# An attention loop in steps of 512 score columns instead of 1024, and three weight-quantising units behind each head instead of two

## The chip, the cores and the metric

The program runs on all 8 cores of one Trainium2 chip. Each core computes one of the 8 sequences of the batch with its own copy of the weights; nothing is exchanged between cores. The metric is the device time of the slowest core in microseconds (us).

## The reference

One transformer layer over x of 2048 tokens by 2048 features (a core's share), with causal attention of 16 heads of 128 features and a feed-forward part whose activations are rounded to 8 bits and whose weights are rounded to -1, 0 or 1 times one scale.

```python
Q = (X @ Wq.T + bq).reshape(B, S, H, d_head) * scale
K = (X @ Wk.T + bk).reshape(B, S, H, d_head) * scale
V = (X @ Wv.T + bv).reshape(B, S, H, d_head)
scores = jnp.where(causal, einsum('bqhd,bkhd->bhqk', Q, K), -inf)
out = einsum('bhqk,bkhd->bqhd', softmax(scores), V).reshape(B, S, D)
attn = out @ Wo.T + bo

h = square(relu(bitlinear(x, w_up)))        # w_up: 4096 x 2048
ffn = bitlinear(h, w_down)                  # w_down: 2048 x 4096

x = x + layernorm(attn(layernorm(x)))
x = x + layernorm(ffn(layernorm(x)))
```

## The kernel before

The program is written as one instruction list per engine (`Prog`, line 34): `p.op` appends an instruction to an engine's list, and `p.wait` appends a wait of that engine for a semaphore value. An engine works through its list in order, so whatever stands behind a wait waits too. ST, SV and SA are the semaphores that TensorE (PE), VectorE (DVE) and ScalarE (ACT) raise. A wait for a value that the same engine has already waited for is left out. `p.sig` on DVE or ACT is a drain and a no-op that raises the semaphore; the profile shows it as line 91.

The stages are, in order:

- Lines 209 to 318: layernorm of x, its transposed copy `y1_fm`, and the sums of |w| that give the rounding thresholds of the feed-forward weights.
- Lines 412 to 710, four groups of four heads: K projection (16 blocks of 16 matmuls on line 434, evicted by ACT on line 440), V projection (line 472, evicted by DVE), norms of K (line 504), then for each of the four heads the Q projection and the attention. A group starts with PE waits for every ACT and DVE signal so far (lines 413 and 414).
- Lines 712 to 714: the units of weight quantising that are left, then a barrier of all engines (line 729).
- Lines 731 to 837: output projection, layernorm, first residual sum. Lines 844 to 1245: the feed-forward part in four blocks of 512 tokens.

**A head.** The Q projection takes four blocks of 16 matmuls (line 558). DVE evicts each one and squares it (lines 569 and 573), and PE sums the squares (line 584). From the norms of Q and K comes a bound `negC` (ACT, lines 603 to 610), the bias of the exp. Then four query blocks `qb` of 512 queries follow. Block qb needs 4(qb+1) chunks of 128 keys, so 4, 8, 12 and 16, which makes 40 chunks a head. The last 4 chunks of each block lie on the diagonal and are multiplied with a mask.

**A step u** is two chunks: two score matmuls into a half of the PSUM tile `psA` (lines 631 and 635), one exp of 1024 columns by ACT from there into `p_t` (line 644), on the diagonal two mask multiplications of 512 columns by DVE (line 654), then four matmuls: twice with a matrix of ones, which sums the denominators (lines 665 and 668), and twice with V (lines 671 and 676). There are 20 steps a head. In PE's list they stand as scores u, wait for exp u (and mask u), the four matmuls of u, scores u+1. At the end of a query block ACT computes 1/sum as exp(-ln(sum)) (lines 687 and 690), DVE multiplies (line 698), and a DMA of the POOL queue stores the result (line 703). The first scores of the next block wait for this reciprocal.

**A unit of weight quantising** (`wq_emit_load`, `wq_emit_quant`, lines 350 to 401) is one load of 1 MB on the POOL queue, three DVE instructions over 2048 columns (lines 381, 383, 386), and four stores on the POOL queue (lines 393 or 397). There are 64 units. They are put into the lists as load, quantise, load, quantise, so the load of a unit stands in the POOL list behind the stores of the unit before. Three units stand ahead of the Q projection of each group (line 535), two behind each head (line 707), and the rest in a loop at the end (line 712).

Of the kernel before, what the change touches and what calls it, by code (L numbers as in the profile page):

```python
# [8 lines left out]
ALU = mybir.AluOpType  # L9
ACT = mybir.ActivationFunctionType  # L10
AX = mybir.AxisListType.X

S = 2048
# [8 lines left out]
NQB = 4  # L22
# [71 lines left out]
def build_core():  # L94
# [12 lines left out]
    out = nc.dram_tensor("out", [S, D], F32, kind="ExternalOutput").ap()  # L107
# [11 lines left out]
    p = Prog(es, nc)  # L119
    ST, SV, SA = (p.sem(s) for s in ("s_t", "s_v", "s_a"))  # L120
# [29 lines left out]
    PSA = es.enter_context(nc.psum_tensor("psA", [128, 2048], F32))  # L150
    PSB = es.enter_context(nc.psum_tensor("psB", [128, 2048], F32))
    PS = [None, None, None, None] + [PSB[:, i * 512:(i + 1) * 512] for i in range(4)]
    S2 = [PSA[:, 0:1024], PSA[:, 1024:2048]]

    for nm, t in (("bq", bq_s), ("bk", bk_s), ("bv", bv_s)):
        p.op("gpsimd", lambda e, nm=nm, t=t: e.dma_start(
            out=t[:], in_=b_in[nm].rearrange("(h e) -> e h", e=128),
# [52 lines left out]
    for i in range(NT):  # L210
        if i >= 2:
# [3 lines left out]
            out=xt[i % 2][:], in_=x_in[i * 128:(i + 1) * 128, :]), f"xl{i % 2}"))  # L215
# [17 lines left out]
        def sapply(e):  # L233
# [11 lines left out]
            out=y1t[i % 2][:], in_=xt[i % 2][:], func=ACT.Identity,  # L245
# [4 lines left out]
            out=y1_fm[:].rearrange("p (c s) -> p c s", s=S)[:, :, i * 128:(i + 1) * 128],  # L250
            in_=y1t[i % 2][:].rearrange("p (c f) -> p c f", f=128)), f"p1tr{i % 2}")
# [4 lines left out]
            out=x_sp[i * 128:(i + 1) * 128, :], in_=xt[i % 2][:]), f"xsp{i % 2}"))  # L256
# [77 lines left out]
    p_t = [sbuf(f"pt{i}", [128, 1024], BF16, ph2) for i in range(2)]  # L334
# [70 lines left out]
    exp_done, mask_done, pv_mm = {}, {}, {}  # L405
# [5 lines left out]
    hq = 0  # L411
    for grp in range(NG):
# [12 lines left out]
        for comb in range(16):  # L425
            hl, r = divmod(comb, NQB)
# [115 lines left out]
        for hl in range(4):  # L542
# [69 lines left out]
                e.drain()  # L612
            p.op("scalar", scap)

            for qb in range(NQB):
                nk = 4 * (qb + 1)
                ns = nk // 2
                qpar = hq % 2
                ns_prev = 2 * ((hq - 1) % NQB + 1) if hq >= 1 else 0
                qsl = qh_t[hpar][:, qb * 512:(qb + 1) * 512]  # L620
                for u in range(ns):
                    sb = u % 2
                    if u >= 2:
                        p.wait("tensor", SA, exp_done[(hq, u - 2)])
                    elif hq >= 1 and ns_prev - 2 + sb >= 0:
                        p.wait("tensor", SA, exp_done[(hq - 1, ns_prev - 2 + sb)])
                    if u == 0 and hq >= 1:
                        p.wait("tensor", SA, a_rec[hq - 1])
                    if u == 0 and hq >= 2:
                        p.wait("tensor", SV, o_evac[hq - 2])  # L630
                    p.op("tensor", lambda e, sb=sb, hl=hl, u=u, qsl=qsl: e.matmul(  # L631
                        S2[sb][:, 0:512],
                        kg[:, hl * S + (2 * u) * 128: hl * S + (2 * u + 1) * 128],
                        qsl, start=True, stop=True))
                    t_smm = p.op("tensor", lambda e, sb=sb, hl=hl, u=u, qsl=qsl: e.matmul(  # L635
                        S2[sb][:, 512:1024],
                        kg[:, hl * S + (2 * u + 1) * 128: hl * S + (2 * u + 2) * 128],
                        qsl, start=True, stop=True), inc=ST)
                    p.wait("scalar", ST, t_smm)
                    if u >= 2:  # L640
                        p.wait("scalar", ST, pv_mm[(hq, u - 2)])
                    elif hq >= 1 and (hq - 1, ns_prev - 2 + sb) in pv_mm:
                        p.wait("scalar", ST, pv_mm[(hq - 1, ns_prev - 2 + sb)])
                    exp_done[(hq, u)] = p.op("scalar", lambda e, sb=sb: e.activation(  # L644
                        out=p_t[sb][:], in_=S2[sb][:, 0:1024], func=ACT.Exp,
                        bias=negC[:], scale=1.0), inc=SA)
                    diag = (2 * u + 1) >= nk - 4
                    if diag:
                        p.wait("vector", SA, exp_done[(hq, u)])
                        for half in range(2):  # L650
                            kc = 2 * u + half
                            if kc >= nk - 4:
                                m = kc - 4 * qb
                                p.op("vector", lambda e, sb=sb, m=m, half=half: e.tensor_tensor(  # L654
                                    out=p_t[sb][:, half * 512:(half + 1) * 512],
                                    in0=p_t[sb][:, half * 512:(half + 1) * 512],
                                    in1=strip[:, 384 - 128 * m: 896 - 128 * m],
                                    op=ALU.mult))
                        mask_done[(hq, u)] = p.sig("vector", SV)
                    p.wait("tensor", SA, exp_done[(hq, u)])  # L660
                    if diag:
                        p.wait("tensor", SV, mask_done[(hq, u)])
                    if u == 0 and qb == 0:
                        p.wait("tensor", SV, cap_v)
                    p.op("tensor", lambda e, sb=sb, u=u: e.matmul(  # L665
                        PS[5][:, :], ones_bf[:, :], p_t[sb][:, 0:512],
                        start=(u == 0), stop=False))
                    p.op("tensor", lambda e, sb=sb, u=u, ns=ns: e.matmul(
                        PS[5][:, :], ones_bf[:, :], p_t[sb][:, 512:1024],
                        start=False, stop=(u == ns - 1)))  # L670
                    p.op("tensor", lambda e, sb=sb, u=u, qpar=qpar, hl=hl: e.matmul(  # L671
                        PS[6 + qpar][:, :],
                        vg[:, (2 * u) * 512 + hl * 128: (2 * u) * 512 + (hl + 1) * 128],
                        p_t[sb][:, 0:512], start=(u == 0), stop=False))
                    pv_mm[(hq, u)] = p.op("tensor",
                        lambda e, sb=sb, u=u, qpar=qpar, hl=hl, ns=ns: e.matmul(  # L676
                            PS[6 + qpar][:, :],
                            vg[:, (2 * u + 1) * 512 + hl * 128: (2 * u + 1) * 512 + (hl + 1) * 128],
                            p_t[sb][:, 512:1024], start=False, stop=(u == ns - 1)),
                        inc=ST)  # L680

                p.wait("scalar", ST, pv_mm[(hq, ns - 1)])
                if hq >= 2:
                    p.wait("scalar", SV, o_evac[hq - 2])

                def srec(e, qpar=qpar):
                    e.activation(out=rcp_t[qpar][:], in_=PS[5][:, :], func=ACT.Ln,
                                 bias=e35_t[:], scale=1.0)
                    e.drain()
                    e.activation(out=rcp_t[qpar][:], in_=rcp_t[qpar][:], func=ACT.Exp,  # L690
                                 bias=0.0, scale=-1.0)
                    e.drain()
                p.op("scalar", srec)
                a_rec.append(p.sig("scalar", SA))
# [12 lines left out]
            for _ in range(2):  # L707
                wq_emit_load(1)
                wq_emit_quant(1)
        q_proj_last[grp] = last_qproj[0]  # L710
# [579 lines left out]
```

How the kernel before makes its waits and increments, by code:

```python
    def wait(self, eng, s, val=None):  # L54
        if isinstance(s, tuple):
            s, val = s
        h, n = self.sems[self.sem(s)]
        if val is None:
            val = n
        assert val <= n, f"wait on future: {s} {val} > {n}"
        if val <= 0:
            return
        if self.last_wait[eng].get(s, 0) >= val:
            return
        self.last_wait[eng][s] = val
        self.ops[eng].append(lambda e, h=h, v=val: e.wait_ge(h, v))
# [1 line left out]
    def op(self, eng, fn, inc=None, k=1):  # L68
        if inc is None:
            self.ops[eng].append(fn)
            return None
        h, _ = self.sems[self.sem(inc)]
        self.sems[inc][1] += k
        tgt = self.sems[inc][1]
        self.ops[eng].append(lambda e, fn=fn, h=h, k=k: fn(e).then_inc(h, k))
        return tgt
```

## Time and profile before

| | us |
|---|---|
| median of 2 runs (6261.99 and 6272.3) | 6267.15 |
| the profiled execution, slowest core | 6197.9 |
| its span from the first to the last instruction (core 3) | 6196.4 |
| spans of the other cores | 6103.6 to 6189.5 |
| TensorE busy, of the span | 2891.6 (47%) |
| VectorE busy | 1890.8 (31%) |
| ScalarE busy | 824.1 (13%) |
| granted TensorE clock, mean of core 3 | 0.764 |

The profiled execution is one execution, 69 us below the median. All durations below come from it. The granted clock is a share of 2.4 GHz; at any moment it is 0.5 or 1, and a mean between them says how much of a stretch ran at which. An engine's idle time is named with what ended it. The attention and the projections lie between 632 and 3824 us of the span, the last units of quantising from 3824 to 4129, the output projection up to 4487, and the feed-forward part after that.

### The profile page before, as it was taken

What the parts mean: (1) busy time and instruction counts of PE and PEld (TensorE: products, weight loads), DVE (VectorE), ACT (ScalarE), POOL (GpSimd) and SP (SyncE); (2) the same over time, 40 slices, a digit from 0 to 9 for tenths busy, and PEclk for the clock granted to TensorE, in tenths of its full rate; (3) what the DMA queues carried; (4) which work ended last, traced back from release to release, by engine and by line L of the source; (5) the groups of instructions that cost most, each with busy time, mean ns of one, the idle gap of its engine ahead of it and who ended that gap; (6) DMA issues with size and microseconds to landing.
All of it is one profiled execution on the core that took longest, in us unless ns stands there. A gap on an engine that the chain in (4) does not pass through costs nothing.

```text
span 6196.4 us, 34317 instructions; the slowest of 8 cores (6103.6 to 6196.4 us)
## 1 busy us (share of the span) xinstructions
PE 2891.6 (47%) x10388; PEld 1096.3 (18%) x10388; DVE 1890.8 (31%) x2752; ACT 824.1 (13%) x929; POOL 380.3 (6%) x716
## 2 busy tenths in 40 slices
PE   0000454445545456444564443028756476377266
PEld 0000211112211122111221111003222132133122
DVE  1145031110221112122121121334464363562662
ACT  1100001221011120111201111000012011111120
POOL 0001110001100001000010000110000000000000
PEclk9999967767667777778776666558778787688687
DMA  6676420001200002110020102331144433343343
GB/s 93 103 233 214 88 58 24 25 24 37 54 24 27 24 24 48 35 37 24 24 34 27 37 31 95 112 139 48 63 132 102 139 106 95 119 113 102 120 113 101
DMA packets 358601, 472.13 MB, mean 76 GB/s; under 512 B 161553, under 2 KB 317201, under 8 KB 337681
## 3 DMA queue, kind: packets, MB, share of 16 engines
q0 software_dynamic: 69136, 251.74, 14.4%
q1 hardware_dynamic: 289282, 218.19, 13.0%
q8 instruction: 86, 1.41, 0.1%
q14 instruction: 97, 0.79, 0.0%
HBM read 385.92 MB, written 83.89 MB: 76 GB/s over the span
## 4 chain that ended last, share of the span: by engine, by line
PE 39%; DVE 17%; DMA 16%; ACT 13%; issue 6%; DVEq 4%; POOL 3%; SPq 2%; ACTq 0%; POOLq 0%
PE psB L1045 6%; ACT pt L644 6%; PE psB L1171 5%; PE psB L434 4%; PE psB L472 4%; PE psB L558 4%; DMA wqch<-wdnt 3%; DMA xt<-x 3%; DMA wqch<-wupt 3%; PE psB L788 3%; PE psB L665 2%; DVE tq_bf L386 2%; PE psB L504 2%; DMA qfm_ar<-qtile 2%; PE psA L631 2%
## 5 line engine op out<-in xcount | busy, mean ns | idle before, releaser
L1045 PE MATMUL psB<-wsl_f,qfm_ar 128*128 128x512 bf16 x2048 | 479.3, 399 | 431.8 <-DMA qfm_ar<-qtile 431.8
L1171 PE MATMUL psB<-wsl_f,qfm_ar 128*128 128x512 bf16 x2048 | 506.8, 414 | 265.2 <-DMA qfm_ar<-qtile 220.0
L644 ACT ACTIVATE pt<-psA,negC 128x1024 bf16<-128x1024 f32 x320 | 356.5, 1114 | 716.4 <-PE psA L635 714.2
L665 PE MATMUL psB<-pt,ones_bf 128*128 128x512 bf16 x320 | 150.2, 469 | 586.7 <-DVEq L91 325.9
L654 DVE TENSOR_TENSOR pt<-pt,strip 128x512 bf16<-128x512 bf16 x256 | 97.5, 422 | 1006.0 <-ACT pt L644 1006.0
L558 PE MATMUL psB<-y_fm,wsl 128*128 128x512 bf16 x1024 | 278.7, 434 | 134.9 <-DVEq L91 134.9
L1045 PEld LDWEIGHTS psB<-wsl_f,qfm_ar 128*128 128x128 bf16 x2048 | 207.3, 102 | 703.8 <-issue 486.1
L1171 PEld LDWEIGHTS psB<-wsl_f,qfm_ar 128*128 128x128 bf16 x2048 | 212.6, 105 | 559.4 <-issue 359.0
L788 PE MATMUL psB<-wo_bf,y_fm 128*128 128x512 bf16 x1024 | 271.8, 434 | 60.2 <-DVEq L91 55.0
L434 PE MATMUL psB<-y_fm,wsl 128*128 128x512 bf16 x1024 | 229.7, 388 | 139.0 <-DVEq L91 84.2
L295 PE MATMUL psB<-smallA,ones_f 128*1 128x4 f32 x2 | 0.2, 166 | 628.6 <-DVEq L91 628.6
L584 PE MATMUL psB<-sq_t,ones_f 128*128 128x512 f32 x128 | 89.6, 789 | 409.9 <-DVEq L91 409.9
L472 PE MATMUL psB<-wsl,y_fm 128*128 128x512 bf16 x1024 | 229.5, 388 | 0.0
L631 PE MATMUL psA<-qh,kg 128*128 128x512 bf16 x320 | 164.5, 514 | 84.2 <-ACTq L91 84.2
L603 ACT ACTIVATE negC<-tinyB 128x1 f32<-128x1 f32 x16 | 3.2, 203 | 1474.6 <-DVEq L91 1474.6
L504 PE MATMUL psB<-sq_t,ones_f 128*128 128x512 f32 x128 | 127.1, 1095 | 146.8 <-DVEq L91 146.8
L1184 DVE TENSOR_SCALAR h2q<-psB,f 128x512 f32<-128x512 f32 x64 | 48.0, 751 | 425.6 <-PE psB L1171 422.2
L665 PEld LDWEIGHTS psB<-pt,ones_bf 128*128 128x128 bf16 x320 | 31.8, 99 | 810.5 <-issue 810.5
L558 PEld LDWEIGHTS psB<-y_fm,wsl 128*128 128x128 bf16 x1024 | 113.8, 111 | 327.6 <-issue 248.1
L635 PE MATMUL psA<-qh,kg 128*128 128x512 bf16 x320 | 167.5, 523 | 0.0
L676 PE MATMUL psB<-pt,vg 128*128 128x512 bf16 x320 | 160.4, 501 | 0.0
L671 PE MATMUL psB<-pt,vg 128*128 128x512 bf16 x320 | 158.2, 494 | 0.0
(159 smaller groups left out, 3331.9 us busy)
## 6 DMA issues: line engine op xcount, KB each, us to landing
wsl_f<-tup_sp SPq DMA_DIRECT2D x512, 128.0 KB, 2.6
wsl_f<-tdn_sp SPq DMA_DIRECT2D x512, 128.0 KB, 2.8
wch<-wupt POOLq DMA_DIRECT2D x16, 2048.0 KB, 8.9
wch<-wdnt POOLq DMA_DIRECT2D x32, 1024.0 KB, 6.5
wqch<-wupt POOLq DMA_DIRECT2D x32, 1024.0 KB, 5.6
wqch<-wdnt POOLq DMA_DIRECT2D x32, 1024.0 KB, 5.9
xt<-x SPq DMA_DIRECT2D x16, 1024.0 KB, 12.3
tup_sp<-tq_bf POOLq DMA_DIRECT2D x128, 128.0 KB, 2.1
```

What stands on the lines that cost most here:

```text
L434: t_mm = p.op("tensor", lambda e, par=par, c=c, hl=hl, r=r, wsl=wsl: e.matmul(PS[par][:, :], wsl[:, c * 512 + hl * 128: c * 512 + (hl + 1) ...
L472: t_mm = p.op("tensor", lambda e, par=par, c=c, t=t, wsl=wsl: e.matmul(PS[par][:, :], y1_fm[:, c * S + t * 128: c * S + (t + 1) * 128], ws ...
L504: t_nk = p.op("tensor", lambda e: e.matmul(PS[6][:, :], ones_f[:, :], sq_t[:], start=True, stop=True), inc=ST)
L558: t_qmm = p.op("tensor", lambda e, c=c, hl=hl, r4=r4, wsl=wsl: e.matmul(PS[4][:, :], wsl[:, c * 512 + hl * 128: c * 512 + (hl + 1) * 128], ...
L631: p.op("tensor", lambda e, sb=sb, hl=hl, u=u, qsl=qsl: e.matmul(S2[sb][:, 0:512], kg[:, hl * S + (2 * u) * 128: hl * S + (2 * u + 1) * 128 ...
L635: t_smm = p.op("tensor", lambda e, sb=sb, hl=hl, u=u, qsl=qsl: e.matmul(S2[sb][:, 512:1024], kg[:, hl * S + (2 * u + 1) * 128: hl * S + (2 ...
L644: exp_done[(hq, u)] = p.op("scalar", lambda e, sb=sb: e.activation(out=p_t[sb][:], in_=S2[sb][:, 0:1024], func=ACT.Exp, bias=negC[:], scal ...
L665: p.op("tensor", lambda e, sb=sb, u=u: e.matmul(PS[5][:, :], ones_bf[:, :], p_t[sb][:, 0:512], start=(u == 0), stop=False))
L676: lambda e, sb=sb, u=u, qpar=qpar, hl=hl, ns=ns: e.matmul(PS[6 + qpar][:, :], vg[:, (2 * u + 1) * 512 + hl * 128: (2 * u + 1) * 512 + (hl ...
L788: t_mm = p.op("tensor", lambda e, par=par, c=c, i=i, r=r: e.matmul(PS[par][:, :], o_full[:, c * S + i * 128: c * S + (i + 1) * 128], wo_bf ...
L1045: t_mm = p.op("tensor", lambda e, par=par, c=c, t=t, j=j: e.matmul(PS[par][:, :], q1fm[:, c * 512 + t * 128: c * 512 + (t + 1) * 128], wsl ...
L1171: t_mm = p.op("tensor", lambda e, par=par, c=c, t=t, s=s: e.matmul(PS[par][:, :], q2fm[:, c * 512 + t * 128: c * 512 + (t + 1) * 128], wsl ...
```

## The change

A step of the attention loop is one chunk of 128 keys instead of two. The two halves of `psA` become four slots `S4` of 512 columns, and `p_t` is used as four slots as well. One score matmul, one exp of 512 columns, one mask multiplication on the diagonal with a signal of its own, one matmul with the ones and one with V make a step, and there are 40 steps a head. The waits follow the slots: a slot is used again after four steps. Apart from that, three units of weight quantising follow each head instead of two. The diff, its core:

```diff
+    S4 = [PSA[:, j * 512:(j + 1) * 512] for j in range(4)]
...
+            def p4(j):
+                return p_t[j // 2][:, (j % 2) * 512:(j % 2 + 1) * 512]
+
...
-                for u in range(ns):
-                    sb = u % 2
-                    if u >= 2:
-                        p.wait("tensor", SA, exp_done[(hq, u - 2)])
...
+                for k in range(nk):
+                    sl = k % 4
+                    if k >= 4:
+                        p.wait("tensor", SA, exp_done[(hq, k - 4)])
+                    elif hq >= 1:
+                        p.wait("tensor", SA, exp_done[(hq - 1, nk_prev - 4 + k)])
+                    if k == 0 and hq >= 1:
                         p.wait("tensor", SA, a_rec[hq - 1])
...
-                    p.op("tensor", ...matmul(S2[sb][:, 0:512], ...))
-                    t_smm = p.op("tensor", ...matmul(S2[sb][:, 512:1024], ...
+                    t_smm = p.op("tensor", lambda e, sl=sl, hl=hl, k=k, qsl=qsl: e.matmul(
+                        S4[sl][:, :],
+                        kg[:, hl * S + k * 128: hl * S + (k + 1) * 128],
                         qsl, start=True, stop=True), inc=ST)
                     p.wait("scalar", ST, t_smm)
...
-                        out=p_t[sb][:], in_=S2[sb][:, 0:1024], func=ACT.Exp,
+                    exp_done[(hq, k)] = p.op("scalar", lambda e, sl=sl: e.activation(
+                        out=p4(sl), in_=S4[sl][:, :], func=ACT.Exp,
                         bias=negC[:], scale=1.0), inc=SA)
-                    diag = (2 * u + 1) >= nk - 4
+                    diag = k >= nk - 4
                     if diag:
...
+                        m = k - 4 * qb
+                        p.wait("vector", SA, exp_done[(hq, k)])
+                        p.op("vector", lambda e, sl=sl, m=m: e.tensor_tensor(
+                            out=p4(sl), in0=p4(sl),
+                            in1=strip[:, 384 - 128 * m: 896 - 128 * m],
+                            op=ALU.mult))
+                        mask_done[(hq, k)] = p.sig("vector", SV)
+                    p.wait("tensor", SA, exp_done[(hq, k)])
                     if diag:
+                        p.wait("tensor", SV, mask_done[(hq, k)])
...
+                    p.op("tensor", lambda e, sl=sl, k=k, nk=nk: e.matmul(
+                        PS[5][:, :], ones_bf[:, :], p4(sl),
+                        start=(k == 0), stop=(k == nk - 1)))
+                    pv_mm[(hq, k)] = p.op("tensor",
+                        lambda e, sl=sl, k=k, qpar=qpar, hl=hl, nk=nk: e.matmul(
                             PS[6 + qpar][:, :],
+                            vg[:, k * 512 + hl * 128: k * 512 + (hl + 1) * 128],
+                            p4(sl), start=(k == 0), stop=(k == nk - 1)),
                         inc=ST)
...
-            for _ in range(2):
+            for _ in range(3):
                 wq_emit_load(1)
                 wq_emit_quant(1)
```

## Rows read from the trace of the kernel before

**Rows 1.** The page: span, chain by engine, groups with busy, mean, idle.

```profile
span 6196.4 us, 34317 instructions; the slowest of 8 cores (6103.6 to 6196.4 us)
...
PE 39%; DVE 17%; DMA 16%; ACT 13%; issue 6%; DVEq 4%; POOL 3%; SPq 2%; ACTq 0%; POOLq 0%
...
L644 ACT ACTIVATE pt<-psA,negC 128x1024 bf16<-128x1024 f32 x320 | 356.5, 1114 | 716.4 <-PE psA L635 714.2
...
L654 DVE TENSOR_TENSOR pt<-pt,strip 128x512 bf16<-128x512 bf16 x256 | 97.5, 422 | 1006.0 <-ACT pt L644 1006.0
```

**Rows 2.** Timeline (start, us, engine, line), third head, an off-diagonal step.

```profile
1239.61 1.11 ACT L644 ACTIVATE pt<-psA,negC 128x1024 bf16<-128x1024 f32 x1 [2.96 <-PE psA L635]
...
1240.87 0.58 PE L665 MATMUL psB<-pt,ones_bf 128*128 128x512 bf16 x1 [1.36 <-ACT pt L644]
...
1241.25 0.63 PE L668 MATMUL psB<-pt,ones_bf 128*128 128x512 bf16 x1
...
1242.95 0.63 PE L635 MATMUL psA<-qh,kg 128*128 128x512 bf16 x1
1243.68 1.11 ACT L644 ACTIVATE pt<-psA,negC 128x1024 bf16<-128x1024 f32 x1 [2.96 <-PE psA L635]
```

**Rows 3.** Timeline at the higher clock, third head, and ACT's alone, fourth head.

```profile
1298.47 0.38 PE L635 MATMUL psA<-qh,kg 128*128 128x512 bf16 x1
1298.94 1.11 ACT L644 ACTIVATE pt<-psA,negC 128x1024 bf16<-128x1024 f32 x1 [1.70 <-PE psA L635]
...
1427.85 1.11 ACT L644 ACTIVATE pt<-psA,negC 128x1024 bf16<-128x1024 f32 x1 [2.96 <-PE psA L635]
1430.66 1.11 ACT L644 ACTIVATE pt<-psA,negC 128x1024 bf16<-128x1024 f32 x1 [1.70 <-PE psA L635]
```

**Rows 4.** 16 head stretches: length, busy by engine, clock, DMA share, GB/s.

```profile
1742.40:1829.61 87.21, 47.40 (x120) 12.91 (x121) 8.17 (x19) 26.23 (x27) 1.62 (x3) 0.61 0.01 5
...
2807.59:2885.74 78.15, 38.34 (x120) 11.42 (x121) 8.17 (x19) 26.23 (x26) 1.62 (x3) 0.78 0.01 5
...
sum 1307.15, PE 667.62 PEld 191.10 DVE 130.69 ACT 419.72 POOL 25.89; mean PE 41.73 PEld 11.94 DVE 8.17 ACT 26.23 POOL 1.62
```

**Rows 5.** Timeline, third head: a diagonal step and the end of its query block.

```profile
1247.46 1.11 ACT L644 ACTIVATE pt<-psA,negC 128x1024 bf16<-128x1024 f32 x1 [2.66 <-PE psA L635]
1248.68 0.76 DVE L654 TENSOR_TENSOR pt<-pt,strip 128x512 bf16<-128x512 bf16 x2 [3.02 <-ACT pt L644]
...
1249.66 0.59 PE L665 MATMUL psB<-pt,ones_bf 128*128 128x512 bf16 x1 [2.30 <-DVEq L91]
...
1250.89 0.63 PE L676 MATMUL psB<-pt,vg 128*128 128x512 bf16 x1
1251.63 0.69 ACT L687 ACTIVATE rcp<-psB,e_t 128x512 f32<-128x512 f32 x1 [3.05 <-PE psB L676]
...
1253.26 0.59 PE L631 MATMUL psA<-qh,kg 128*128 128x512 bf16 x1 [1.73 <-ACTq L91]
```

**Rows 6.** Groups of ACT by form: two others that write 512 columns.

```profile
L440 ACT ACTIVATE kg<-psB,bk_s,sc_qk 128x512 bf16<-128x512 f32 x64 | 49.8, 778 | 611.3 <-PE psB L434 611.3
...
L690 ACT ACTIVATE rcp<-rcp 128x512 f32<-128x512 f32 x64 | 40.3, 629 | 4.7 <-issue 0.3
```

**Rows 7.** Chain in order of time (unit loads), and the group of line 434.

```profile
1034.50 5.51 DMA wqch<-wupt
1047.75 5.48 DMA wqch<-wupt
...
3823.62 6.37 DMA wqch<-wdnt
...
4115.45 6.17 DMA wqch<-wdnt
...
L434 PE MATMUL psB<-y_fm,wsl 128*128 128x512 bf16 x1024 | 229.7, 388 | 139.0 <-DVEq L91 84.2 <-DMA wsl<-wkt 54.8
```

More of the change, by code:

```diff
@@ L613, in build_core @@
             p.op("scalar", scap)
+            def p4(j):
+                return p_t[j // 2][:, (j % 2) * 512:(j % 2 + 1) * 512]
             for qb in range(NQB):
                 nk = 4 * (qb + 1)
-                ns = nk // 2
                 qpar = hq % 2
-                ns_prev = 2 * ((hq - 1) % NQB + 1) if hq >= 1 else 0
+                nk_prev = 4 * ((hq - 1) % NQB + 1) if hq >= 1 else 0
                 qsl = qh_t[hpar][:, qb * 512:(qb + 1) * 512]
-                for u in range(ns):
-                    sb = u % 2
-                    if u >= 2:
-                        p.wait("tensor", SA, exp_done[(hq, u - 2)])
-                    elif hq >= 1 and ns_prev - 2 + sb >= 0:
-                        p.wait("tensor", SA, exp_done[(hq - 1, ns_prev - 2 + sb)])
-                    if u == 0 and hq >= 1:
+                for k in range(nk):
[5 more added lines that the diff above has]
+                    if k == 0 and hq >= 1:
@@ L628, in build_core @@
                         p.wait("tensor", SA, a_rec[hq - 1])
-                    if u == 0 and hq >= 2:
+                    if k == 0 and hq >= 2:
                         p.wait("tensor", SV, o_evac[hq - 2])
[L631 to L637, printed above, removed]
+                    t_smm = p.op("tensor", lambda e, sl=sl, hl=hl, k=k, qsl=qsl: e.matmul(
+                        S4[sl][:, :],
+                        kg[:, hl * S + k * 128: hl * S + (k + 1) * 128],
@@ L638, in build_core @@
                         qsl, start=True, stop=True), inc=ST)
                     p.wait("scalar", ST, t_smm)
[L640 to L644, printed above, removed]
-                        out=p_t[sb][:], in_=S2[sb][:, 0:1024], func=ACT.Exp,
+                    if k >= 4:
+                        p.wait("scalar", ST, pv_mm[(hq, k - 4)])
+                    elif hq >= 1 and (hq - 1, nk_prev - 4 + k) in pv_mm:
+                        p.wait("scalar", ST, pv_mm[(hq - 1, nk_prev - 4 + k)])
@@ L646, in build_core @@
+                    exp_done[(hq, k)] = p.op("scalar", lambda e, sl=sl: e.activation(
+                        out=p4(sl), in_=S4[sl][:, :], func=ACT.Exp,
                         bias=negC[:], scale=1.0), inc=SA)
-                    diag = (2 * u + 1) >= nk - 4
+                    diag = k >= nk - 4
                     if diag:
[L649 to L659, printed above, removed]
@@ L660, in build_core @@
-                    p.wait("tensor", SA, exp_done[(hq, u)])
+                        m = k - 4 * qb
[6 more added lines that the diff above has]
+                    p.wait("tensor", SA, exp_done[(hq, k)])
@@ L661, in build_core @@
                     if diag:
-                        p.wait("tensor", SV, mask_done[(hq, u)])
-                    if u == 0 and qb == 0:
+                        p.wait("tensor", SV, mask_done[(hq, k)])
+                    if k == 0 and qb == 0:
                         p.wait("tensor", SV, cap_v)
[L665 to L676, printed above, removed]
+                    p.op("tensor", lambda e, sl=sl, k=k, nk=nk: e.matmul(
+                        PS[5][:, :], ones_bf[:, :], p4(sl),
+                        start=(k == 0), stop=(k == nk - 1)))
@@ L677, in build_core @@
+                    pv_mm[(hq, k)] = p.op("tensor",
+                        lambda e, sl=sl, k=k, qpar=qpar, hl=hl, nk=nk: e.matmul(
                             PS[6 + qpar][:, :],
-                            vg[:, (2 * u + 1) * 512 + hl * 128: (2 * u + 1) * 512 + (hl + 1) * 128],
-                            p_t[sb][:, 512:1024], start=False, stop=(u == ns - 1)),
+                            vg[:, k * 512 + hl * 128: k * 512 + (hl + 1) * 128],
+                            p4(sl), start=(k == 0), stop=(k == nk - 1)),
@@ L680, in build_core @@
                         inc=ST)
-                p.wait("scalar", ST, pv_mm[(hq, ns - 1)])
+                p.wait("scalar", ST, pv_mm[(hq, nk - 1)])
                 if hq >= 2:
```

## The prediction

> **What bounds the kernel now.** I read the page first. The span is 6196.4 us and TensorE is busy in 47% of it, so no engine is at its limit. The chain that ended last goes from engine to engine: PE 39%, DVE 17%, DMA 16%, ACT 13%. The exp on line 644 is busy for 356.5 us, but ACT idles 716.4 us ahead of it, 714.2 of them for the scores [rows 1]. Work that waits in turn is priced by its hops, so I went to the places that the diff touches: the loop over the scores, and the quantising of the FFN weights between heads.
>
> For the loop I took the timeline of one head. PE issues the scores of step u (lines 631 and 635), then waits for the exp of the same u, then issues the two sums and the two PV matmuls, then the next scores. Nothing of step u+1 stands ahead of the wait for step u, so PE and ACT never work at the same time here. A whole off-diagonal step at the 1.2 GHz clock is 1243.68 - 1239.61 = 4.07 us: exp 1.114, 0.146 from its end to the first sum, 0.38 to the second matmul, 4 x 0.427 to the sixth, 0.73 from the start of the last score matmul to the next exp [rows 2].
>
> The same step takes 2.81 us (1427.85 to 1430.66) where the clock is at 2.4 GHz: ACT then idles 1.70 us instead of 2.96, a last score matmul starts 0.47 us ahead of its exp, and what is left of the step, 2.81 - 1.114 - 0.146 - 0.47, is five distances of 0.216 us between matmuls [rows 3]. So the clock matters as much as any count here. The stretches view, one stretch a head from its first exp to its fourth Ln, gives 1307.15 us in sum, 81.70 a head. The granted clock lies between 0.61 (87.21 us) and 0.78 (78.15 us) [rows 4]; it goes back and forth between 1.2 and 2.4 GHz inside each head.
>
> **The loop: counts.** The loop goes from 20 steps of 1024 columns a head to 40 steps of 512. The matmuls stay 6 for 1024 columns. What doubles is a round: exp start, exp to PE, PE to exp, and on the diagonal ACT to DVE and DVE to PE. The order of waits is the old one: scores k, wait for exp k, sum k, PV k, scores k+1. The four slots S4 would allow scores k+1 to be issued early, but the program order does not use them, so nothing is overlapped that was not before.
>
> **The exp.** 1024 columns take 1114 ns. No exp of 512 is in the trace; the nearest is the Ln on line 687, also 512 columns from PSUM with a bias tile, at 0.69 us [rows 5]. I take 0.687, between the ends 0.629 (line 690, from SBUF) and 0.778 (line 440, with a scale tile) [rows 6]. So two halves cost 1.374 instead of 1.114. At 640 exps the ends are -37 and +58 us.
>
> **A step of 512 at 1.2 GHz.** Off the diagonal: 0.687 + 0.146 + 0.38 (sum to PV) + 0.427 (PV to scores) + 0.73 = 2.37 us [rows 2]. On the diagonal the before kernel has 2.20 us from exp start to the first sum: 1.114, 0.106, two masks in 0.76, 0.22 (1247.46, 1248.68, 1249.66) [rows 5]. With one mask of 0.422 [rows 1] that is 0.687 + 0.106 + 0.422 + 0.22 = 1.435, and the step 1.435 + 0.38 + 0.427 + 0.73 = 2.97. At the end of a query block: 1.435 + 0.38 + 0.74 (last PV start to Ln) + 1.63 (Ln to next scores) + 0.68 (one matmul of 0.59 and 0.09 to ACT) = 4.87 [rows 5]. To the fourth Ln of a head: 1.435 + 0.38 + 0.74 = 2.56.
>
> **A head, all at 1.2 GHz.** There are 24 off-diagonal steps, 12 diagonal ones that have a successor in their block, 3 block ends and the last one: 24 x 2.37 + 12 x 2.97 + 3 x 4.87 + 2.56 = 109.7 us. The same sum for the kernel before is 12 x 4.07 + 4 x 5.02 + 3 x 6.91 + 4.17 = 93.8 (5.02 = 2.20 + 0.38 + 4 x 0.427 + 0.73, in the same way 6.91 and 4.17), and the trace has 81.7: it owes 12.1 us a head to its stretches at 2.4 GHz. The straight line through the two heads of rows 4 gives 93 us at a clock of 0.50, so the sum is sound.
>
> **The clock.** This is the choice that decides the size. Between each two query blocks the clock falls back to 1.2 GHz. Inside a head it rises again only behind a run of six matmuls at 1.2 GHz, 6 x 0.427 = 2.56 us without a gap: the exp at 1427.85 still stands behind such a run, its wait is 2.96 us, and the next wait is 1.70 [rows 3]. The changed loop has no such run: after every third matmul, 1.28 us, PE waits 1.1 us off the diagonal and 1.7 us on it. At 2.4 GHz the run would be 0.65 us and PE would do still less between its waits, so I see nothing that lifts the clock and nothing that holds it. I take 1.2 GHz for the whole of every head: 16 x (109.7 - 81.7) = **+448 us**. If the mix of clocks stayed as it is, the cost is that of the rounds alone: 0.67 for an off-diagonal pair (2 x 2.37 - 4.07; at 2.4 GHz 2 x 1.735 - 2.81 = 0.66), 0.92 for a diagonal pair and 1.36 for a head's last, so 12 x 0.665 + 7 x 0.92 + 1.36 = 15.8 a head, +253 us.
>
> The Trainium skill, page "TensorE: Matmul & The Clock Gate", section "A second HAM failure mode: psum-queue depth-cycling", tells of a kernel whose engine idles shortly between groups of matmuls and whose clock swings between the two levels for it. The clocks in rows 4 agree for the kernel before. Taken for the changed kernel too it speaks for the mix and +253 us rather than +448.
>
> **The quantising units.** There are 64 units. Three a group stand ahead of the Q projection, unchanged; behind each head there are now three instead of two. Before, 22 units come after the last head; now 64 - 12 - 45 = 7. So 15 units move from the tail to the ends of 15 heads. In the tail nothing runs beside them, and a unit costs (4115.45 - 3823.62)/21 = 13.9 us. Behind a head the pitch from load to load is 13.25 us at 1034.50 [rows 7]; the other pairs lie between 13.1 and 14.6, mean 13.5. A unit is a load, then DVE, then the stores, and the next load is issued on the POOL queue behind those stores, so nothing is prefetched and three units take three pitches.
>
> What covers them? Only the first 16 matmuls of the next head's Q projection, about 7 us, and those lie under the first unit already. The eviction on line 569 stands behind the units on DVE, PE's norm matmul waits for it, and the head for that. Between groups the K projection is evicted by ACT and could run beside the units, but PE waits on line 414 for every DVE signal; the trace charges 84.2 us of the idle time ahead of line 434 to it [rows 7]. So the third unit is paid in full: 15 x (13.5 - 13.9) = **-6 us**. Its five POOL issues (one load, four stores) are behind the head's o_sp store, and what follows them on POOL, the V weights, waits for the K projection anyway; the SP queue is not passed. If all 15 were covered they would give back 15 x 13.9 = 208 us.
>
> **The sum.** 448 - 6 = +442 us. The profiled execution took 6197.9 us, so 6640 by its own measure. The median of the runs shown is 69 us above it; I put the same difference on the median: 6267 + 442 = 6709, and say **6705 us**, +7%.
>
> **The rivals.**
> A. The clock keeps its mix. For it: the old gap of 1.5 us is longer than the new of 1.1, and fast stretches survive several old gaps. Against: no run of six matmuls is left to raise it. 253 - 6 = +247 us, 6445 on the profiled execution, 6514 on the median.
> B. The moved units are covered. For it: DVE is idle through most of a head. Against: they stand between two heads in every queue, and line 414. 448 - 208 = +240, 6507.
> C. The other side, not slower: shorter gaps hold TensorE at 2.4 GHz through the whole attention. A step would be 0.833 + 0.216 + 0.216 + 0.47 = 1.735 off and 1.435 + 0.902 = 2.34 on the diagonal, a block end 4.24, the last 2.14: 24 x 1.735 + 12 x 2.34 + 3 x 4.24 + 2.14 = 84.6 us a head, 16 x 2.9 - 6 = +40 us, 6307, within 2%. It decides once a head takes under 81.7 + 131/16 = 89.9 us, that is with four fifths of the way from 109.7 to 84.6 covered. Against it: the clock falls at each block end now, and those gaps stay. For it only that gaps inside a block shrink. The Trainium skill, same page, section "HAM oscillation — how this bites in real kernels", puts the loss of the clock down to long waits between bursts of matmuls, and by that rule alone C and its +40 us would be likelier; but rows 2 show 1.2 GHz at gaps of 1.5 us, with no long wait near, so the trace bears it out only for the block ends, and I leave C at 0.04.
>
> **How the numbers follow.** Forecast 0.66, A 0.20, B 0.04, C 0.04, the rest (something between the clocks, or a cost I do not see) 0.06. The bounds of the exp put the forecast at 6672 to 6767, and by the profiled execution's own measure it is 6640, so its own range is 6640 to 6770. To leave out no more than 2 in 10 the range has to reach down to A: 6490 to 6775. A measurement here tells 2% from no change, 125 us. The forecast, A and B are all beyond that: slower 0.93, same 0.05, faster 0.02.
>
> **What would show it.** Line for the exp: x640 at about 687 ns; if it is 0.63 or 0.78, that term moves. A timeline in a head: steps of 2.37 and 2.97 us. Granted clock over the 16 head stretches near 0.50 and 110 us each; 0.65 to 0.75 and about 97 us would be A, 0.9 and more C. Gaps between heads longer by 13 us, and 7 units (about 97 us) between the last head and the output projection instead of 22 (306 us); if the gaps grow by much less, B. The forecast is wrong above all if runs of three matmuls are enough to raise the clock.

## The result

| | before | after |
|---|---|---|
| median | 6205.08 us (10 runs, 6173.99 to 6272.3) | 6661.55 us (11 runs, 6632.02 to 6728.5) |
| profiled execution | 6197.9 us | 6640.1 us |
| its span (slowest core) | 6196.4 us (core 3) | 6638.6 us (core 1) |
| granted clock, mean of the slowest core | 0.764 | 0.705 |

The ratio is 1.075, 95% interval 1.070 to 1.081. The change makes the kernel slower by 7.5%, 456 us between the medians and 442 us between the profiled executions.

The page of the changed kernel (line 643 is its exp, 650 the mask, 634, 660 and 664 the score, sum and PV matmul):

```profile
span 6638.6 us, 35789 instructions; the slowest of 8 cores (6547.1 to 6638.6 us)
...
PEclk9999955555755556755556655555878868788688
...
PE 40%; DVE 17%; DMA 15%; ACT 13%; issue 6%; DVEq 4%; POOL 2%; SPq 2%; ACTq 1%; POOLq 0%
...
L643 ACT ACTIVATE pt<-psA,negC 128x512 bf16<-128x512 f32 x640 | 440.8, 689 | 1133.7 <-PE psA L634 1131.7
L650 DVE TENSOR_TENSOR pt<-pt,strip 128x512 bf16<-128x512 bf16 x256 | 109.0, 426 | 1474.1 <-ACT pt L643 1474.1
```

The heads lie in the sixth to the 27th digit of the clock row, which are mostly 5, half speed; the 6 and 7 among them are the K and V projections. The exp is called 640 times. It is busy for 84 us more than in [rows 1], but ACT's idle time ahead of it has grown by 417 us, from 716.4 to 1133.7, nearly all of it spent waiting for the score matmul. So ACT's own work is the smaller part of the loss; the larger part is time in which ACT waits, for the hops between the engines and for matmuls that run at the lower clock.

A timeline of two off-diagonal steps, from exp to exp, the counterpart of [rows 2] (PE's and ACT's rows; weight loads left out):

```profile
1380.61 0.69 ACT L643 ACTIVATE pt<-psA,negC 128x512 bf16<-128x512 f32 x1 [1.68 <-PE psA L634]
...
1381.44 0.58 PE L660 MATMUL psB<-pt,ones_bf 128*128 128x512 bf16 x1 [0.93 <-ACT pt L643]
...
1381.82 0.63 PE L664 MATMUL psB<-pt,vg 128*128 128x512 bf16 x1
...
1382.25 0.63 PE L634 MATMUL psA<-qh,kg 128*128 128x512 bf16 x1
1382.98 0.69 ACT L643 ACTIVATE pt<-psA,negC 128x512 bf16<-128x512 f32 x1 [1.68 <-PE psA L634]
...
1385.34 0.69 ACT L643 ACTIVATE pt<-psA,negC 128x512 bf16<-128x512 f32 x1 [1.68 <-PE psA L634]
```

A step of 512 columns takes 2.37 us, so two of them 4.73 where one step of 1024 took 4.07 at this clock and 2.81 at the higher one. And here it is 1.2 GHz in every step: the matmuls follow each other after 0.38 and 0.43 us all through the head (0.22 us where the clock is 2.4 GHz).

The stretches of the heads (first exp to fourth Ln: length, busy by engine, clock, DMA share, GB/s), the counterpart of [rows 4]:

```profile
1932.34:2042.40 110.06, 57.68 (x120) 11.38 (x121) 8.89 (x19) 31.50 (x47) 1.62 (x3) 0.50 0.01 4
2110.18:2219.96 109.78, 57.67 (x120) 11.39 (x121) 8.89 (x19) 31.50 (x46) 1.62 (x3) 0.50 0.01 4
...
sum 1759.97, PE 922.22 PEld 181.01 DVE 142.16 ACT 504.00 POOL 25.91; mean PE 57.64 PEld 11.31 DVE 8.88 ACT 31.50 POOL 1.62
```

All 16 heads take 109.8 to 110.4 us, and all 16 have a granted clock of 0.50, where the heads before had 0.61 to 0.78. The span divides like this (the slowest core of each):

| part | before | after | difference |
|---|---|---|---|
| up to the first exp | 950.9 | 952.4 | +1.5 |
| 16 head stretches | 1307.2 | 1760.0 | +452.8 |
| 12 gaps between heads of a group | 675.2 (56.3 each) | 818.6 (68.2 each) | +143.4 |
| 3 gaps between groups | 886.9 | 951.4 | +64.5 |
| last Ln to the first matmul of the output projection | 322.5 | 114.9 | -207.6 |
| from there to the end | 2053.7 | 2041.3 | -12.4 |
| sum | 6196.4 | 6638.6 | +442.2 |

One of the gaps between groups (332.9 us) is 24 us longer on this core than the other two (309.3 and 309.1); core 3 of the same execution has 309.0 there. With it, what the moved units cost in the gaps and what they give back behind the last head add up to +0.3 us (143.4 + 64.5 - 207.6), without it to some -23 us. Either way the head stretches hold the whole loss.

### The profile page after: what moved, and what is told of

The parts are those of the page before. It is cut to its first block, busy times and chain, and to the rows that moved or that the text cites. A ratio compares the mean times of both kernels' runs of the same rounds, so it can differ in the third digit from the quotient of the medians.

```text
span 6638.6 us, 35789 instructions; the slowest of 8 cores (6547.1 to 6638.6 us)
## 1 busy us (share of the span) xinstructions
PE 3149.7 (47%) x10388; PEld 1087.2 (16%) x10388; DVE 1902.2 (29%) x2752; ACT 908.4 (14%) x1249; POOL 380.3 (6%) x716
## 3 DMA queue, kind: packets, MB, share of 16 engines
q0 software_dynamic: 69136, 251.74, 13.5%
## 4 chain that ended last, share of the span: by engine, by line
PE 40%; DVE 17%; DMA 15%; ACT 13%; issue 6%; DVEq 4%; POOL 2%; SPq 2%; ACTq 1%; POOLq 0%
ACT pt L643 7%; PE psB L660 6%; PE psB L1033 6%; PE psB L1159 5%; PE psA L634 4%; PE psB L664 4%; PE psB L435 4%; PE psB L473 4%; PE psB L559 3%; DMA xt<-x 3%; DMA wqch<-wdnt 3%; PE psB L776 2%; DMA wqch<-wupt 2%; DVE tq_bf L387 2%; PE psB L505 2%
## 5 line engine op out<-in xcount | busy, mean ns | idle before, releaser
L660 PE MATMUL psB<-pt,ones_bf 128*128 128x512 bf16 x640 | 373.3, 583 | 790.3 <-DVEq L91 431.9
L643 ACT ACTIVATE pt<-psA,negC 128x512 bf16<-128x512 f32 x640 | 440.8, 689 | 1133.7 <-PE psA L634 1131.7
L634 PE MATMUL psA<-qh,kg 128*128 128x512 bf16 x640 | 397.7, 621 | 83.9 <-ACTq L91 83.9
L664 PE MATMUL psB<-pt,vg 128*128 128x512 bf16 x640 | 404.0, 631 | 0.0
L660 PEld LDWEIGHTS psB<-pt,ones_bf 128*128 128x128 bf16 x640 | 66.8, 104 | 1329.9 <-issue 1329.9
L473 PE MATMUL psB<-wsl,y_fm 128*128 128x512 bf16 x1024 | 243.2, 405 | 0.0
L559 PEld LDWEIGHTS psB<-y_fm,wsl 128*128 128x128 bf16 x1024 | 112.6, 110 | 324.2 <-issue 243.3
L691 POOL DMA_DIRECT2D o_sp<-otb x64 | 34.5, 540 | 2194.1 <-DVEq L91 2194.1
L435 PEld LDWEIGHTS psB<-y_fm,wsl 128*128 128x128 bf16 x1024 | 104.9, 103 | 317.5 <-issue 232.0
```

What stands on the lines that cost most here:

```text
L435: t_mm = p.op("tensor", lambda e, par=par, c=c, hl=hl, r=r, wsl=wsl: e.matmul(PS[par][:, :], wsl[:, c * 512 + hl * 128: c * 512 + (hl + 1) ...
L473: t_mm = p.op("tensor", lambda e, par=par, c=c, t=t, wsl=wsl: e.matmul(PS[par][:, :], y1_fm[:, c * S + t * 128: c * S + (t + 1) * 128], ws ...
L559: t_qmm = p.op("tensor", lambda e, c=c, hl=hl, r4=r4, wsl=wsl: e.matmul(PS[4][:, :], wsl[:, c * 512 + hl * 128: c * 512 + (hl + 1) * 128], ...
L634: t_smm = p.op("tensor", lambda e, sl=sl, hl=hl, k=k, qsl=qsl: e.matmul(S4[sl][:, :], kg[:, hl * S + k * 128: hl * S + (k + 1) * 128], qsl ...
L643: exp_done[(hq, k)] = p.op("scalar", lambda e, sl=sl: e.activation(out=p4(sl), in_=S4[sl][:, :], func=ACT.Exp, bias=negC[:], scale=1.0), i ...
L660: p.op("tensor", lambda e, sl=sl, k=k, nk=nk: e.matmul(PS[5][:, :], ones_bf[:, :], p4(sl), start=(k == 0), stop=(k == nk - 1)))
```

## The experiments

The theory going in: the loss is 28.3 us a head, of which about 16 are the doubled rounds of waits and about 12 the clock, which falls because PE's runs are three matmuls long and no longer six; the moved units are neutral. The rivals: the units do part of the work; the clock follows PE's idle share or the number of exps, not the run; and the narrow step would pay if the order of the instructions were right.

### The loop alone, the units alone

`loop_only` is the changed kernel with

```diff
-            for _ in range(3):
+            for _ in range(2):
                 wq_emit_load(1)
                 wq_emit_quant(1)
```

> The changed loop alone: 40 steps of 512 columns a head, but two units behind each head as in the kernel before. My theory: the whole loss is the loop's, 16 x 28.3 = +450 us (110 us a head at a granted clock of 0.50), and the third unit behind a head is worth nothing either way, so this kernel is at about 1.073 of the kernel before, as the full change is, within 10 us. Rival: the third unit does part of the work (it is covered, and hides a larger loss of the loop): then this kernel is slower than the full change by up to 200 us, about 1.105.

`units_only` is the kernel before with the same line changed the other way, from 2 to 3.

> The loop of the kernel before, and three units behind each head instead of two. My theory: 15 units leave the tail (13.9 us each) and are paid at 15 heads' ends (12 to 13.5 us each), so the ratio is 0.995 to 1.003. Rival (the moved units are covered): -208 us, ratio 0.967. The gaps between heads would say which: from 56 to 68 us, or unchanged.

The loop alone gave a ratio of 1.072 (1.069 to 1.076), the units alone 0.9997 (0.997 to 1.002). Stretches of two heads of the loop alone, and after it of the units alone:

```profile
1856.37:1966.42 110.05, 57.72 (x120) 11.41 (x121) 8.89 (x19) 31.43 (x47) 1.62 (x3) 0.50 0.01 4
2023.65:2133.42 109.77, 57.71 (x120) 11.43 (x121) 8.89 (x19) 31.43 (x46) 1.62 (x3) 0.50 0.01 4
```

```profile
1795.49:1882.82 87.33, 47.52 (x120) 12.92 (x121) 8.16 (x19) 26.23 (x27) 1.62 (x3) 0.61 0.01 5
1953.54:2032.94 79.40, 39.59 (x119) 11.68 (x120) 8.16 (x19) 26.23 (x26) 1.62 (x3) 0.77 0.01 5
```

The loop alone has the heads of the full change (110 us at 0.50) with the gap of the kernel before: 2023.65 - 1966.42 = 57.2 us. The units alone have the heads of the kernel before (82.2 us in the mean) with the wider gap: 1953.54 - 1882.82 = 70.7 us, 69.9 in the mean of 12. So the two parts are independent, the third unit behind a head is paid in full where it stands, and the tail gives the same amount back. Between groups too: PE's idle time ahead of the K projection, put down to DVE's signals, is 126.4 us in 3 places where [rows 7] has 84.2, 14 us each.

```profile
L434 PE MATMUL psB<-y_fm,wsl 128*128 128x512 bf16 x1024 | 230.6, 389 | 181.2 <-DVEq L91 126.4 <-DMA wsl<-wkt 54.9
```

### Is it the number of exps?

`exp_split` is the kernel before with the exp in two halves and nothing else:

```diff
+                    p.op("scalar", ...activation(out=p_t[sb][:, 0:512],
+                        in_=S2[sb][:, 0:512], func=ACT.Exp, ...))
-                        out=p_t[sb][:], in_=S2[sb][:, 0:1024], func=ACT.Exp,
+                        out=p_t[sb][:, 512:1024], in_=S2[sb][:, 512:1024], func=ACT.Exp,
```

> The kernel before with one edit: the exp of 1024 columns becomes two of 512, both behind both score matmuls, and PE still waits for the second. PE keeps its runs of six matmuls; ACT pays the fixed part of an exp twice. Theory that the clock goes by the length of the run: the clock stays between 0.6 and 0.8 in the heads, and the cost is 320 x (2 x 0.689 - 1.114) = +84 us or a little less where two instructions overlap, ratio about 1.013. Rival, that the clock goes by how much PE idles or by the number of exps: the clock falls to 0.50 in the heads, and the cost is 16 x (93.8 + 5.3 - 81.7) = +278 us, ratio about 1.045.

The ratio is 1.005 (1.002 to 1.009), and the heads keep their clock, 0.65 to 0.81. The stretches below begin at the second exp of a head, 0.59 us after the first, so a head is 83.7 us long in the mean and not 83.1:

```profile
1768.00:1848.24 80.24, 37.97 (x119) 11.43 (x120) 8.16 (x19) 28.69 (x46) 1.62 (x3) 0.79 0.01 5
1903.87:1984.66 80.79, 38.52 (x119) 11.44 (x120) 8.16 (x19) 28.69 (x46) 1.62 (x3) 0.77 0.02 5
...
sum 1329.29, PE 651.07 PEld 188.49 DVE 130.65 ACT 459.01 POOL 25.88; mean PE 40.69 PEld 11.78 DVE 8.17 ACT 28.69 POOL 1.62
```

So 640 exps of 512 columns do not lower the clock as long as PE has its runs of six, although PE now waits longer ahead of each run. The cost is also less than half of the 84 us written down:

```profile
1240.22 0.69 ACT L644 ACTIVATE pt<-psA,negC 128x512 bf16<-128x512 f32 x1 [3.90 <-PE psA L635]
1240.81 0.68 ACT L647 ACTIVATE pt<-psA,negC 128x512 bf16<-128x512 f32 x1
```

The second exp starts 0.59 us after the first, 0.10 before its end. Back to back, a pair ends 0.59 + 0.68 = 1.27 us after its start instead of 1.114, so 0.16 more, and 320 x 0.16 = 50 us; the heads measured some 32 us more in sum (1329.29 + 16 x 0.59 against 1307.15), at a clock that happened to be somewhat higher. In the changed loop each exp stands alone behind a wait, and the overlap is lost.

### Is it the run?

`run_of_six` and `run_of_five` are the changed kernel with three or two more matmuls a step. They write a PSUM bank that is free during the attention, and nobody reads them.

```diff
+                    for _x in range(3):    # run_of_five: range(2)
+                        p.op("tensor", lambda e, sl=sl: e.matmul(
+                            PS[4][:, :], ones_bf[:, :], p4(sl), start=True, stop=True))
                     p.op("tensor", lambda e, sl=sl, k=k, nk=nk: e.matmul(
                         PS[5][:, :], ones_bf[:, :], p4(sl),
```

> The changed kernel with three more matmuls a step (ones with the fresh exp tile, into a PSUM bank that nobody reads then), ahead of the sum: PE has runs of six again, between the same waits. The extra results are not used. Theory that a run of six raises the clock: the clock in the heads goes up to about 0.7, a fast step is 0.687 + 0.146 + 5 x 0.216 + 0.47 = 2.38 us, just as long as the step with three matmuls at 1.2 GHz, and a head takes about 135 us. Rival, that the waits in every step hold the clock down whatever runs between them: 0.50 and 109.7 + 40 x 1.28 = 161 us a head.

> The changed kernel with two more matmuls a step instead of three (ones with the fresh exp tile into a PSUM bank that nobody reads then; the extra results are not used), so runs of five, 2.13 us at 1.2 GHz, between the same waits. It asks whether the length of the run decides, or merely more matmuls. If the length decides and five are too few, the clock in the heads is 0.50 and a head takes 109.9 + 40 x 0.85 = 144 us, longer than the 141 us measured with six. If more matmuls simply raise the clock step by step, it lies between 0.50 and 0.67 and a head takes about 125 us.

Stretches of two heads with six, then with five:

```profile
2023.79:2165.69 141.90, 89.52 (x241) 25.91 (x242) 8.89 (x19) 31.48 (x47) 1.62 (x3) 0.67 0.01 3
2235.18:2379.26 144.08, 91.98 (x241) 26.30 (x242) 8.88 (x19) 31.48 (x46) 1.62 (x3) 0.65 0.01 3
...
sum 2253.93, PE 1416.29 PEld 410.76 DVE 142.17 ACT 503.67 POOL 25.89; mean PE 88.52 PEld 25.67 DVE 8.89 ACT 31.48 POOL 1.62
```

```profile
2075.49:2219.67 144.18, 91.86 (x200) 23.28 (x201) 8.88 (x19) 31.43 (x46) 1.62 (x3) 0.50 0.01 3
2291.09:2434.98 143.89, 91.85 (x200) 23.29 (x201) 8.88 (x19) 31.43 (x47) 1.62 (x3) 0.50 0.01 3
...
sum 2305.75, PE 1469.02 PEld 371.04 DVE 142.04 ACT 502.87 POOL 25.89; mean PE 91.81 PEld 23.19 DVE 8.88 ACT 31.43 POOL 1.62
```

With five matmuls between the same waits all 16 heads stay at 0.50 and take 144.1 us, which is the number written down for that case. With six the clock is 0.64 to 0.82 and a head takes 140.9 us: 40 matmuls more and 3 us less. The forecast for six was 135; there are stretches of six steps and more in which the clock stays at 1.2 GHz although the runs are six long. So a run of six raises the clock sometimes, and with the waits of the old order shorter runs never did, in any of the 16 heads of the four kernels that have them (three a run in the changed kernel, loop_only and units_under, five in run_of_five). Nor does PE's share of busy time put the kernels in order: PE was busy for 51% of a head before (667.62 of 1307.15 us), at a clock of 0.61 to 0.78, and for 64% in run_of_five (1469.02 of 2305.75 us), at 0.50. Whether it needs six matmuls or only that time was not tried, and what decides in which of the steps it rises is open. The kernel itself ends at a ratio of 1.145 (1.140 to 1.149) with six; with five there is a single run, of 7250.8 us, so what is said of five rests on the 16 heads of that run.

### Is it the order?

`scores_ahead` is the changed kernel with the scores of step k+1 in PE's list ahead of the wait for exp k. The same instructions, in another order; the waits for the reciprocal and for the bank of the PV sum move from the scores to the matmuls that need them.

```diff
-                for k in range(nk):
-                    <scores k, exp k, mask k>; wait exp k; <sum k, PV k>
+            for j in range(LA):                  # LA = 1
+                emit_scores(j)                   # scores j, exp j, mask j
+            for i in range(40):                  # through all query blocks of the head
+                if i + LA < 40:
+                    emit_scores(i + LA)
+                wait exp i; <sum i, PV i>
```

> The changed kernel with the scores of step k+1 put ahead of PE's wait for exp k (the order that four slots allow), nothing else. My theory: the rounds are paid because nothing is overlapped; with one step ahead a step takes what ACT takes, about 0.69 + 0.15 to 0.3, so 0.85 to 1.0 us off the diagonal if PE keeps up (3 x 0.427 = 1.28 at 1.2 GHz, 0.65 at 2.4), and PE's runs close up and raise the clock. A head takes 45 to 60 us instead of 110, the ratio to the kernel before is 0.86 to 0.92. Rival: PE is bound by its own waits and the clock stays at 1.2 GHz, then a step is at least 1.4 us and a head 65 to 75 us, ratio about 0.95 to 0.98.

The ratio is 0.904 (0.896 to 0.911). Stretches of two heads, and a piece of the timeline:

```profile
1654.50:1700.02 45.52, 32.35 (x120) 9.38 (x121) 8.88 (x19) 30.96 (x46) 1.62 (x3) 0.96 0.03 10
1770.87:1816.15 45.28, 33.13 (x120) 9.33 (x121) 8.88 (x19) 31.21 (x46) 1.62 (x3) 0.96 0.03 9
...
sum 733.69, PE 531.90 PEld 150.03 DVE 142.08 ACT 498.31 POOL 25.89; mean PE 33.24 PEld 9.38 DVE 8.88 ACT 31.14 POOL 1.62
```

```profile
2025.30 0.38 PE L669 MATMUL psB<-pt,ones_bf 128*128 128x512 bf16 x1
...
2025.73 0.38 PE L630 MATMUL psA<-qh,kg 128*128 128x512 bf16 x1
...
2026.12 0.38 PE L669 MATMUL psB<-pt,ones_bf 128*128 128x512 bf16 x1
...
2026.21 1.51 ACT L639 ACTIVATE pt<-psA,negC 128x512 bf16<-128x512 f32 x2 [0.23 <-PE psA L630]
```

A step off the diagonal now takes 0.82 us (2025.30 to 2026.12) or 0.91, in turn, instead of 2.37, and ACT waits 0.23 us ahead of every second exp instead of 1.68 ahead of each. A head takes 45.9 us instead of 110.0, with the clock at 0.86 to 1.00. The doubled rounds were never a price of the narrow step as such: they cost because PE and ACT took turns.

The clock stays high here with runs of three matmuls, between which PE waits some 0.2 us off the diagonal (the next three start 0.39 to 0.49 us after the last matmul, where 0.22 would be without a wait). How it gets there, the first block of the same head shows:

```profile
2003.52 0.59 PE L669 MATMUL psB<-pt,ones_bf 128*128 128x512 bf16 x1 [3.07 <-DVEq L91]
...
2005.61 0.63 PE L630 MATMUL psA<-qh,kg 128*128 128x512 bf16 x1
2006.50 0.58 PE L669 MATMUL psB<-pt,ones_bf 128*128 128x512 bf16 x1 [0.26 <-DVEq L91]
...
2010.52 0.38 PE L669 MATMUL psB<-pt,ones_bf 128*128 128x512 bf16 x1 [1.51 <-ACTq L91]
```

At 1.2 GHz three matmuls take 1.28 us, longer than an exp with its 0.69, so the threes close up: the six matmuls from 2003.52 to 2005.61 start 0.38 to 0.43 us apart, and after a short wait five more follow before the clock is high. All rises inside the heads of this kernel came in or behind such closed-up stretches of five to twelve matmuls; none came behind three that stood alone. So the new order does two things at once, and no run separates them: it gives the longer runs back where the clock is low, and it shortens the waits where the clock is high.

### Are the units only badly placed?

`units_under` is the changed kernel with its loop as it is, the three units behind the query blocks 0, 1 and 2 instead of behind block 3, and one load issued ahead.

```diff
+        if grp == 0:
+            wq_emit_load(1)              # each load one unit ahead from here on
         for _ in range(3):
             wq_emit_load(1)
             wq_emit_quant(1)
...
                 hq += 1
+                if qb < 3:
+                    wq_emit_load(1)
+                    wq_emit_quant(1)
-            for _ in range(3):
-                wq_emit_load(1)
-                wq_emit_quant(1)
```

> The changed kernel with its three units a head behind the query blocks 0, 1 and 2 instead of behind block 3, and with the load of each unit issued one unit ahead. The loop is that of the changed kernel. It asks whether the units are only badly placed: DVE has nothing to do off the diagonal (9, 19 and 28 us after those blocks). Theory: the gaps between heads fall from 68 us to about 30 (without the 13 us pitches; the first 41 us to the first Q eviction become about 7), heads stay at 110 us, the tail stays at 7 units, and the kernel takes 15 x 38 = 570 us less than the changed one: ratio about 0.98. Rival: the units delay the masks or the loads stall DVE inside the heads, and heads get longer by up to what the gaps lose: ratio 1.07.

```profile
1750.15:1860.53 110.38, 57.72 (x120) 11.40 (x121) 23.19 (x28) 31.43 (x46) 13.28 (x18) 0.50 0.14 47
1893.03:2002.78 109.75, 57.72 (x120) 11.40 (x121) 23.19 (x28) 31.43 (x47) 13.27 (x18) 0.50 0.14 47
```

The ratio is 0.958 (0.951 to 0.966). The gap is 1893.03 - 1860.53 = 32.5 us, 30.2 in the mean, instead of 68.2. The heads are as long as without the units, though DVE is busy for 23.2 us in them instead of 8.9: DVE's idle time inside the heads takes the units at no cost. On the slowest cores the 15 gaps give back 628 us against the changed kernel (12 x 38.0 within the groups and 172 between them, where the loads ahead of the Q projections are now one ahead too), and the part behind the last head is 48 us shorter, with 4 units in it instead of 7. That is 100 us more than the 570 written down, which had 38 us for each gap between groups too, where it is 57, and still 7 units at the end.

### All of it together

`ahead_and_under` has both edits, `two_ahead` the same with LA = 2. `wide_ahead` has both edits on the old step of 1024 columns with its two halves of `psA` (scores one step ahead).

> Both edits at once: scores one step ahead, units behind the query blocks with their loads one unit ahead. If both theories hold the savings do not add up fully, because the stretches off the diagonal shrink to 4, 8 and 12 us while a unit takes 5 us of DVE and its stores 4 to 5 more: 0.80 to 0.84 of the kernel before. If the units now hold up the masks, heads get 5 to 10 us longer and it is 0.84 to 0.88.

> As the kernel with scores one step ahead and the units behind the query blocks, but with scores two steps ahead. One ahead measured 49 us a head at a clock of 0.93. On the diagonal a step's way is exp, mask, sum, PV in turn, 0.69 + 0.11 + 0.42 + 0.22 + 0.9 us, and one step ahead hides only part of it. Theory: 16 diagonal steps a head get 0.2 to 0.4 us shorter, 3 to 6 us a head, ratio to the kernel before 0.78 to 0.79. Rival: ACT is the bound already at 40 x 0.69 = 28 us plus its gaps for other reasons (the ends of the query blocks), then nothing moves: 0.798.

> The steps of 1024 columns of the kernel before, with the scores one step ahead and the units behind the query blocks with their loads one ahead, so the same two edits on the old step. It asks whether the narrow step is of any use once the order is right. An exp of 1024 takes 1.114 instead of 2 x 0.69, and a step has half the rounds, but its runs on the diagonal are longer in turn. Theory: about the same as with the narrow step, 0.79 to 0.81. If the two halves of psA are too few and PE and ACT wait in turn, 0.82 to 0.85.

| kernel | ratio to before (95%) | head, us | gap in a group, us |
|---|---|---|---|
| before | 1 | 81.7 | 56.3 |
| the change | 1.075 (1.070 to 1.081) | 110.0 | 68.2 |
| scores_ahead | 0.904 (0.896 to 0.911) | 45.9 | 69.7 |
| units_under | 0.958 (0.951 to 0.966) | 110.0 | 30.2 |
| ahead_and_under | 0.798 (0.793 to 0.804) | 49.3 | 29.6 |
| two_ahead | 0.786 (0.781 to 0.791) | 43.2 | 30.2 |
| wide_ahead | 0.788 (0.783 to 0.793) | 44.0 | 30.8 |

`two_ahead` is the fastest that was run, 21% under the kernel before: its profiled execution took 4883 us. The second step ahead is worth 6.1 us a head. In `ahead_and_under` the heads are 3.4 us longer than in scores_ahead, less than the 5 to 10 us that were written down for units that hold up the masks. The old step of 1024 columns comes out the same as `two_ahead` within the intervals; both have 1024 columns of scores ahead. With 512 ahead the narrow step is slower (0.798, heads of 49.3 us against 44.0). So with the right order and as many columns ahead the width of the step does not matter, and with the old order the narrow one loses 7%.

## Why the prediction was right

It named +442 us between the profiled executions and 7% on the median; measured are 442 us and 7.5%. Its absolute time, 6705 us, was 43 us too high, because it put the forecast difference on the median of two runs, and further runs of the kernel before brought that median down from 6267 to 6205 us. That the sum meets the measured 442 to the microsecond is luck: the parts measured +452.8 (heads) and +0.3 (units, with the one long gap in it), and the stages ahead of the first exp and from the output projection on, where the sum has nothing, -10.9. Executions of one kernel differ by more than that. By its own steps:

- **The exp**: 0.687 forecast from the Ln of the same size, 0.689 measured.
- **The steps**: 2.37 us forecast, 2.37 measured off the diagonal; 2.97 forecast on it, 1373.32 - 1370.34 = 2.98 measured:

```profile
1370.34 0.69 ACT L643 ACTIVATE pt<-psA,negC 128x512 bf16<-128x512 f32 x1 [2.29 <-PE psA L634]
1371.13 0.43 DVE L650 TENSOR_TENSOR pt<-pt,strip 128x512 bf16<-128x512 bf16 x1 [2.55 <-ACT pt L643]
...
1373.32 0.69 ACT L643 ACTIVATE pt<-psA,negC 128x512 bf16<-128x512 f32 x1 [2.29 <-PE psA L634]
```

- **The clock**: 1.2 GHz in every head was the riskiest step, and it was chosen because every rise inside a head stood behind a run of six, which holds for all 16 heads of the trace before. The granted clock is 0.50 in all 16 heads. That the run is the reason was only argued then; run_of_six and run_of_five bear it out for this loop, with the waits unchanged, and exp_split with the number of exps changed and the run kept. scores_ahead shows the limit of the wording: runs of three are enough to keep a clock that is high already, where the waits between them are short.
- **A head**: 109.7 forecast, 110.0 measured, so 453 us where the sum has 448. The split into 253 us for the rounds and 195 for the clock remains a calculation; no run had the narrow step, the old order and the old mix of clocks.
- **The units**: -6 us forecast. On the slowest cores the gaps and the tail add up to +0.3 us, or to some -23 us without the one long gap, and the units alone measured 0.9997 +- 0.002, so -2 +- 14 us. The gap grew by 12.0 and not by 13.5 us within a group.
- **Rival A** (the mix stays, +247) and **rival C** (2.4 GHz throughout, +40) fell by the clock of 0.50. Here waits of about 1.1 us were enough to keep TensorE at 1.2 GHz once no run of six stood between them (granted clock 0.50 in all 16 heads). Under C the rule on long waits of the Trainium skill, page "TensorE: Matmul & The Clock Gate", section "HAM oscillation — how this bites in real kernels", was weighed, by which alone C would be likelier; the measurement decides against it. **Rival B** (the units are covered) fell by the gaps. What B described can be had, but only by moving the units, as units_under does.

## What to carry to other kernels

Before making a step smaller, look at whether the engines overlap at all: if each step waits for its own result ahead of the next, smaller steps only buy more waits, and putting the next step's first instruction ahead of the wait is worth far more (here 0.90 instead of 1.075 with the same instructions). A chain that alternates between TensorE and another engine has to be priced at TensorE's clock as it will be, not as it was: take the granted clock by stretch, see what stood before each rise, and ask whether that is still there. Work that fills in elsewhere should go where its engine idles, and not between two stages that need that engine.

## What the runs showed of the hardware

- More matmuls between the same waits made a head shorter: 240 matmuls in 40 runs of six took 140.9 us, 200 in runs of five 144.1 us, because the clock rose with the former only (0.64 to 0.82 against 0.50). A run of six did not always raise it.
- The clock can stay high with runs of three matmuls (0.86 to 1.00 in scores_ahead) when the waits between them are about 0.2 us off the diagonal, and even through a single wait of 1.5 us (2010.52). It stays at half speed with runs of three or five when they are 1.1 us. Its rises in scores_ahead came in or behind stretches of five or more matmuls at 1.2 GHz without such a wait.
- Two exps of 512 columns back to back take 1.27 us from the first's start to the second's end, and 1.38 us of ACT's time when each stands behind a wait.
